# Zones: the high half of each batch's third zone formed on GpSimd in place of ScalarE

## The chip, the cores and the metric

The kernel runs on one core of a Trainium2 chip. The metric is the device time of one execution in microseconds; of the kernel before, three runs are at hand, with a median of 1853.0 us (1852.78 to 1854.95). Engines are named as the profile names them: PE is TensorE (PEld its weight loads), ACT is ScalarE, DVE is VectorE, POOL is GpSimd, SP is SyncE. A line number such as L2237 is a line of the kernel before.

## The reference, cut to the last layer

The reference applies eight residual layers to 32 batches of 128x128: an attention and a mixture, four times. The change lies in the last one alone, in which each batch is sent through three of eight "zones":

```python
def _L3_ffn_ref(x, W1, b1, W2, b2, Wa, Wb):      # called with _layernorm(x); x is (32, 128, 128)
    pooled = x.mean(axis=1)
    probs = jax.nn.softmax(jnp.tanh(pooled @ W1 + b1) @ W2 + b2, axis=-1)
    top_p, top_i = jax.lax.top_k(probs, 3)
    top_w = top_p / top_p.sum(axis=-1, keepdims=True)
    w = jnp.einsum('bk,bke->be', top_w, jax.nn.one_hot(top_i, 8, dtype=x.dtype))
    zone_outputs = jnp.zeros_like(x)
    for e in range(8):
        z = jax.nn.gelu(x @ Wa[e]) @ Wb[e]       # Wa: 128x512, Wb: 512x128
        zone_outputs = zone_outputs + z * w[:, e, None, None]
    return x + zone_outputs
```

## The kernel before, in words

The kernel works through the layers one after the other. The last, the function `zones` (L1994), first normalises and transposes the batches, picks three zones and three weights per batch, and then runs one block (from L2154) in which five engines work at once, each with its own straight, unrolled program, tied together by semaphores. That block is the one that the change edits.

It runs over 32 batches b with three zones k = 0, 1, 2 each; n = 3b + k counts the 96 zones, and "the third zone" is k = 2. Products are done in float16 pairs: a value is split into a high half (the value rounded to float16) and a low half (what the rounding left). One zone passes through these steps:

- **up** (PE, L2179 to L2187): four column blocks of three matmuls each, input times first weight matrix, into `h_ps[:, k]`; the last one raises `h_done`. `h_ps`, `h`, `h_hi` and `h_lo` have three places each, one per k.
- **Gelu** (ACT, L2234): `h` from `h_ps`, 128x512, raises `h_ready`. It waits for `h_done`, and for the low half of zone n-3, which read the same place of `h`.
- **high half** (ACT, L2237): `h_hi` = `h` times the zone's weight (a column of `w_all`), rounded to float16, raises `hi_ready`. It waits for its own Gelu and for `z_done` of zone n-3.
- **low half** (DVE, L2258): `h_lo` = `h` times weight minus `h_hi`, raises `lo_ready`.
- **down** (PE, L2189 to L2201): four times two matmuls, `h_hi` (L2197) and `h_lo` (L2199) against the second weight matrix, summed over the three zones in `z_ps[:, u]`, u = b % 2; raises `z_done`. It waits for `lo_ready` of its zone.

After the low half of k = 1, DVE also finishes the batch before (`finish`, L2243): two operations, L2248 and L2250, which add `z_ps` to `x` and write `o`; SP then stores it (L2269). POOL has no program in this block.

PE's order is written out by hand (L2207 to L2223): up runs two zones ahead, so that in turn n PE does up(n+2), then down(n). Which zone a batch takes is known only on the chip, so the weights' addresses are computed in PE's own registers: `addresses_up` and `addresses_down` do it for turn n right after down(n-1) has been issued, and once in two batches, after down of k = 0 of an odd batch, `zones_of` (L2158) first loads the packed zone numbers of the next two batches from SBUF. The loop is:

```python
for k in range(TOP):
    ahead = (b, 2, ...) if k == 0 else (b + 1, k - 1, ...)
    addresses_up(ahead[2])
    addresses_down(e[u][k])
    up(*ahead)
    down(b, u, k, e[u][k])
    if u == 1 and k == 0 and b + 1 < B:
        e_next = zones_of(b // 2 + 1)
```

`over_batches` (L85) calls an engine's `step` for b = 0 to 31; `wait` (L78) is a semaphore wait that is left out where its value is below 1.

Of the kernel before, what the change touches and what calls it, by code (L numbers as in the profile page):

```python
# [77 lines left out]
def wait(eng, sem, value):  # L78

    if isinstance(value, int) and value < 1:  # L80
        return
    eng.wait_ge(sem, value)


def over_batches(eng, step, n=B):  # L85

    for b in range(n):
        step(b, b % 2, n - 1)
# [731 lines left out]
def inverse_roots(nc, pool, m, ln_ready, at, pow_ready, done, cols):  # L820

    pool.wait_ge(ln_ready, at)
    nc.gpsimd.tensor_tensor(m["rstd"][:, cols], m["lnv"][:, 4, cols], m["lnv"][:, 5, cols], ALU.pow).then_inc(pow_ready, 1)
    pool.wait_ge(pow_ready, done + 1)
    nc.gpsimd.tensor_tensor(m["nmr"][:, cols], m["lnv"][:, 0, cols], m["rstd"][:, cols], ALU.mult).then_inc(pow_ready, 1)
# [1168 lines left out]
def zones(nc, m, a, out):  # L1994
# [3 lines left out]
    TOP, F = 3, 4  # L1998
# [3 lines left out]
    with ExitStack() as ctx:  # L2002
        def sb(n, shape, dt=F32):
            return ctx.enter_context(nc.sbuf_tensor(f"z_{n}", shape, dt))
# [4 lines left out]
        sem = Semaphores(nc, ctx, "z")  # L2009
# [13 lines left out]
        w_all = sb("w_all", [P, B * TOP])  # L2023
        h, h_hi, h_lo = sb("h", [P, TOP, F, P]), sb("h_hi", [P, TOP, F, P], F16), sb("h_lo", [P, TOP, F, P], F16)
# [8 lines left out]
        with nc.Block() as block:  # L2033

            @block.gpsimd
            def _(pool):
                inverse_roots(nc, pool, m, ln_ready, 1, pow_ready, 0, slice(28, B))

                def step(g, u, last=None):
                    pool.wait_ge(xn_ready, g + 1)  # L2040
                    x = m["x"][:, bass.ds(G * g, G), :]
                    nc.gpsimd.tensor_tensor(x, x, xn[:, u], ALU.add).then_inc(x_sum, 1)

                over_batches(pool, step, NG)
# [54 lines left out]
        with nc.Block() as block:  # L2099
# [50 lines left out]

        h_done, h_ready, hi_ready, lo_ready, z_done, x_ready, o_ready = (
            sem("h_done"), sem("h_ready"), sem("hi_ready"), sem("lo_ready"), sem("z_done"), sem("x_ready"), sem("o_ready"))
        stored = [sem("stored0"), sem("stored1")]
        with nc.Block() as block:  # L2154

# [69 lines left out]
            @block.scalar  # L2225
            def _(act):
                act.preload_act_table(ACT.Gelu_apprx_tanh)

                def step(b, u, last=None):
                    for k in range(TOP):  # L2230
                        n = TOP * b + k
                        act.wait_ge(h_done, n + 1)
                        wait(act, lo_ready, n - 2)
                        act.activation(h[:, k], h_ps[:, k], ACT.Gelu_apprx_tanh, scale=1.0 / WS).then_inc(h_ready, 1)  # L2234
                        act.wait_ge(h_ready, n + 1)
                        wait(act, z_done, n - 2)
                        act.activation(h_hi[:, k], h[:, k], ACT.Copy, scale=w_all[:, n:n + 1]).then_inc(hi_ready, 1)  # L2237

                over_batches(act, step)

            @block.vector
            def _(dve):
                def finish(b, u):  # L2243
                    dve.wait_ge(z_done, TOP * (b + 1))

                    wait(dve, stored[u], 8 * (b - u))
                    x = m["x"][:, b, :]
                    dve.scalar_tensor_tensor(x, z_ps[:, u, 0:D], 1.0 / WS, x, ALU.mult, ALU.add).then_inc(x_ready, 1)  # L2248
                    dve.wait_ge(x_ready, b + 1)
                    dve.scalar_tensor_tensor(o[:, u, :], z_ps[:, u, D:2 * D], 1.0 / WS, x, ALU.mult, ALU.add)\  # L2250
                        .then_inc(o_ready, 1)

                def step(b, u, last=None):
                    for k in range(TOP):
                        n = TOP * b + k
                        w = w_all[:, bass.ds(n, 1)]
                        dve.wait_ge(hi_ready, n + 1)
                        dve.scalar_tensor_tensor(h_lo[:, k], h[:, k], w, h_hi[:, k], ALU.mult, ALU.subtract).then_inc(lo_ready, 1)  # L2258
                        if k == 1 and not (isinstance(b, int) and b == 0):
                            finish(b - 1, 1 - u)  # L2260

                over_batches(dve, step)
                finish(B - 1, 1)
# [87 lines left out]
def program(nc, a, out):  # L2351

    with ExitStack() as ctx:
# [71 lines left out]
        def cuts(t, n=512):  # L2425
# [23 lines left out]
        attention(nc, m, "a3", 32, 4, 8, 0.5, False, False, True, "x", "sel4x2", 28,  # L2449
                  [(m["z_wa"], a["z_wa"]), (m["z_wb"], a["z_wb"])], m["z_in"], z_split)  # L2450
        zones(nc, m, a, out)


# [108 lines left out]
```

## Time and profile before

| what | value |
|---|---|
| median of 3 runs | 1853.0 us (1852.78 to 1854.95) |
| the profiled execution's own time | 1852.82 us |
| its span, first to last instruction | 1851.0 us |
| the block that is edited, within the span | from about 1704 us to 1848 us |
| PE busy | 1612.9 us (87%) |
| DVE busy | 1229.6 us (66%) |
| ACT busy | 1231.3 us (67%) |
| POOL busy | 485.2 us (26%) |
| mean granted TensorE clock, whole span | 0.938 |

The shares are averages over eight layers that have different limits; what counts here is the last 144 us. Matmuls overlap in PE's pipeline, so a matmul that is shown as 0.22 us long may follow the one before it by 0.06 us. The profile names a releaser for each wait from semaphore events; where an instruction has nothing left to wait for, the time can stand as "issue", or under the semaphore that was touched last.

### The profile page before, as it was taken

How to read it: one execution, taken by the hardware profiler on the slowest of the kernel's cores; microseconds unless marked ns; L12 is line 12 of the kernel's file. 1: busy time of each engine (PE TensorE's matmuls, PEld its weight loads, DVE VectorE, ACT ScalarE, POOL GpSimd, SP SyncE). 2: the span in 40 equal slices, each digit the busy share in tenths (PEclk: the TensorE clock that was granted, in tenths of full speed). 3: DMA queues.
4: the chain of work that ended last, by engine and by line, in shares of the span. 5: the costliest groups of instructions: out<-in, count | busy, mean ns of one | idle time of the engine just before them, and what ended most of it. 6: DMA issues, size and time to landing. Idle time of an engine off the chain costs nothing. (4 is left out here: it accounts for less than half of the span.)

```text
span 1851.0 us, 66760 instructions
## 1 busy us (share of the span) xinstructions
PE 1612.9 (87%) x27248; PEld 1253.9 (68%) x27248; DVE 1229.6 (66%) x3149; ACT 1231.3 (67%) x2296; POOL 485.2 (26%) x728
## 2 busy tenths in 40 slices
PE   2999868876776999989997999988889999996998
PEld 1888757762333788757775777754468778775887
DVE  3798657757224676544455787768858888875665
ACT  1899527764223788768884666655567888872888
POOL 2111226662004122258883111112311110012000
PEclk9999859997997999979998999999989999995999
DMA  7200000000001000000000000000020000000000
GB/s 275 61 3 3 2 1 2 2 2 0 3 3 57 15 3 3 3 2 2 2 2 1 3 3 3 2 2 2 2 93 3 3 3 3 3 3 1 16 18 18
DMA packets 18831, 29.04 MB, mean 16 GB/s; under 512 B 11467, under 2 KB 15964, under 8 KB 17381
## 3 DMA queue, kind: packets, MB, share of 16 engines
q1 hardware_dynamic: 18100, 21.96, 3.5%
q8 instruction: 222, 3.64, 0.8%
q10 hardware_dynamic: 432, 2.83, 0.4%
q14 instruction: 77, 0.62, 0.1%
HBM read 22.68 MB, written 2.10 MB: 13 GB/s over the span
## 5 line engine op out<-in xcount | busy, mean ns | idle before, releaser
L356 DVE TENSOR_REDUCE a_mx<-a_s 128x8 f16<-128x1024 f32 x320 | 391.3, 1223 | 159.3 <-PE a_s L670 159.2
L516 ACT ACTIVATE big<-a_s 128x1024 f32<-128x1024 f32 x256 | 262.8, 1026 | 51.4 <-PE a_s L684 48.5
L238 POOL COPY a_vx<-a_v 128x128 f32<-128x128 f32 (+1 forms) x128 | 35.4, 277 | 655.0 <-issue 620.7
L684 PE MATMUL a_s<-negident,a_mx 128*128 128x128 f16 x2560 | 198.2, 220 | 0.3 <-issue 0.3
L684 PEld LDWEIGHTS a_s<-negident,a_mx 128*128 128x128 f16 x2560 | 156.8, 99 | 22.3 <-issue 1.0
L1318 POOL TENSOR_TENSOR m_h_lo<-m_h,m_h_hi 128x512 f16<-128x512 f32 x128 | 145.7, 1159 | 40.6 <-PE m_z_ps L1266 25.6
L670 PE MATMUL a_s<-a_kst,a_qst 32*128 32x128 f16 x2560 | 128.2, 218 | 24.8 <-ACT big L516 16.2
L670 PEld LDWEIGHTS a_s<-a_kst,a_qst 32*128 32x128 f16 x2560 | 74.4, 93 | 95.5 <-issue 72.3
L698 PE MATMUL a_o<-big,a_vx 128*32 128x128 f32 x4096 | 138.3, 276 | 0.0
L522 ACT ACTIVATE a_u<-a_o 128x512 f32<-128x512 f32 x160 | 95.9, 599 | 59.3 <-PE a_o L698 59.2
L1209 DVE SCALAR_TENSOR_TENSOR x_all<-m_z_ps,m_wgt_s,x_all 128x128 f32<-128x128 f32 x256 | 72.2, 345 | 89.7 <-PE m_z_ps L1266 89.2
L678 PE MATMUL a_s<-a_qst,a_kst 32*128 32x128 f16 x2560 | 127.2, 217 | 0.3 <-DVE a_mx L356 0.3
L698 PEld LDWEIGHTS a_o<-big,a_vx 128*32 128x32 f32 x4096 | 104.0, 109 | 15.6 <-issue 6.0
L2258 DVE SCALAR_TENSOR_TENSOR z_h_lo<-z_h,z_w_all,z_h_hi 128x512 f16<-128x512 f32 x96 | 72.2, 752 | 56.0 <-ACT z_h_hi L2237 54.1
L1299 ACT ACTIVATE m_h<-m_h_ps,cols 128x512 f32<-128x512 f32 x128 | 85.5, 687 | 29.0 <-PE m_h_ps L1254 24.4
L707 PE MATMUL a_out<-mats,a_u 128*128 128x128 f32 x640 | 98.7, 277 | 3.0 <-issue 1.9
L506 ACT ACTIVATE a_kst<-a_stack 128x512 f16<-128x512 f32 x160 | 96.5, 603 | 3.6 <-PE a_stack L628 1.9
L1264 PE MATMUL m_z_ps<-pool,m_h_hi 128*128 128x128 f16 x512 | 89.9, 220 | 1.0 <-DVE x_all L1209 1.0
L1265 PE MATMUL m_z_ps<-pool,m_h_hi 128*128 128x128 f16 x512 | 89.8, 220 | 0.0
L1266 PE MATMUL m_z_ps<-pool,m_h_lo 128*128 128x128 f16 x512 | 89.8, 220 | 0.0
L1515 POOL TENSOR_TENSOR big<-e_h,big 128x512 f16<-128x512 f32 x64 | 77.2, 1206 | 47.9 <-ACT big L1648 47.9
L607 PE MATMUL a_in<-mats,a_xn 128*128 128x128 f32 x128 | 42.0, 328 | 49.9 <-DVE a_xn L292 48.2
(354 smaller groups left out, 5191.2 us busy)
## 6 DMA issues: line engine op xcount, KB each, us to landing
pool<-in_e_w SPq DMA_DIRECT2D x2, 2048.0 KB, 10.3
x_all<-in_x SPq DMA_DIRECT2D x4, 512.0 KB, 13.4
ctxT<-in_ctxT ACTq DMA_DIRECT2D x1, 2048.0 KB, 10.2
pool<-in_m_w SPq DMA_DIRECT2D x2, 1024.0 KB, 5.9
pool<-in_z_wa SPq DMA_DIRECT2D x1, 2048.0 KB, 7.9
pool<-in_z_wb SPq DMA_DIRECT2D x1, 2048.0 KB, 12.4
out<-z_o SPq DMA_DIRECT2D x32, 64.0 KB, 1.6
mats<-in_mats SPq DMA_DIRECT2D x1, 1472.0 KB
```

Source lines behind the costliest of these rows:

```text
L356: dve.tensor_reduce(mx[:, p % 2, :], s_ps[:, pair(p)].rearrange("p i j t -> p (i j) t"), AX.X, ALU.max).then_inc(mx_ready, 1)
L506: act.activation(kst[:, u, 4 * half:4 * half + 4, :], stack_ps[:], ACT.Copy).then_inc(kst_ready, 1)
L516: act.activation(pr[:, u if NH == 1 else p // 2, pair(p)], s_ps[:, pair(p)], ACT.Exp, scale=scale).then_inc(p_ready, 1)
L522: act.activation(u_sb[:], o_ps[:], ACT.Copy).then_inc(u_ready, 1)
L670: last = pe.matmul(s_ps[:, i, j, :], qst[r, u, c // SHARED, :], kst[r, u, c, :], start=first, stop=True, skip_group_check=True)
L678: pe.matmul(s_ps[:, i, j, :], kst[r, u, c, :], qst[r, u, c // SHARED, :], start=first, stop=False, skip_group_check=True)
L684: last = pe.matmul(s_ps[:, i, j, :], mx[:, p % 2, 4 * n + j:4 * n + j + 1].broadcast_to([P, P]), m["negident"][:], start=False, stop=True, ...
L698: last = pe.matmul(o_ps[W * i:W * i + W, jj, :], vx[:, u, h // 2 if differs else h, :], pr[:, u if NH == 1 else half, i, jj, :], start=Tru ...
L707: last = pe.transpose(out_ps[:, jj, :], u_sb[:, jj, :], m["mat"]["ident"])
L1264: pe.matmul(z_ps[:, e % 2, i, :], h_hi[:, e % 4, f, t], w2_hi[:, e, f, :], start=(f == 0), stop=False)
L1265: pe.matmul(z_ps[:, e % 2, i, :], h_hi[:, e % 4, f, t], w2_lo[:, e, f, :], start=False, stop=False)
L1318: nc.gpsimd.tensor_tensor(h_lo[:, e % 4, f, :], h[:, e % 2, f, :], h_hi[:, e % 4, f, :], ALU.subtract).then_inc(hlo_ready, 1)
```

## The change

For k = 2, ACT skips the high half. POOL gets a program in the block: for each batch it waits for the third zone's Gelu (`h_ready`) and for the down product that read the same place before (`z_done`), multiplies `h` by the weight into `h_hi`, and raises a new semaphore, `third_ready`. DVE waits for `third_ready` ahead of the third zone's low half, and the counts of `hi_ready`, which now rises twice a batch, are adapted.

```diff
+        third_ready = sem("third_ready")
...
                         act.activation(h[:, k], h_ps[:, k], ACT.Gelu_apprx_tanh, scale=1.0 / WS).then_inc(h_ready, 1)
+                        if k == TOP - 1:
+                            continue
                         act.wait_ge(h_ready, n + 1)
                         wait(act, z_done, n - 2)
                         act.activation(h_hi[:, k], h[:, k], ACT.Copy, scale=w_all[:, n:n + 1]).then_inc(hi_ready, 1)
...
+            @block.gpsimd
+            def _(pool):
+                def step(b, u, last=None):
+                    k = TOP - 1
+                    n = TOP * b + k
+                    pool.wait_ge(h_ready, n + 1)
+                    wait(pool, z_done, n - 2)
+                    nc.gpsimd.tensor_scalar(h_hi[:, k], h[:, k], w_all[:, n:n + 1], None, ALU.mult).then_inc(third_ready, 1)
+
+                over_batches(pool, step)
...
-                        dve.wait_ge(hi_ready, n + 1)
+                        if k == TOP - 1:
+                            dve.wait_ge(third_ready, b + 1)
+                        else:
+                            dve.wait_ge(hi_ready, (TOP - 1) * b + k + 1)
                         dve.scalar_tensor_tensor(h_lo[:, k], h[:, k], w, h_hi[:, k], ALU.mult, ALU.subtract).then_inc(lo_ready, 1)
```

## Rows read from the trace of the kernel before

**Rows 1.** Windows: stretch in us; its length; busy us per engine (instructions); granted clock; DMA

```profile
1748.76:1757.52 8.76, 8.42 (x123) 7.55 (x120) 5.46 (x11) 7.88 (x13) 0.00 (x0) 1.00 0.06 17
```

**Rows 2.** Waits, 1704 to 1851 us: who waited for whom, total us, times, longest

```profile
DVE z_h_lo L2258 <- ACT z_h_hi L2237: 54.1, 69, 4.7
ACT z_h L2234 <- PE zp_h_ps L2186: 11.4, 18, 1.8
...
PE zp_h_ps L2184 <- ACT z_h L2234: 6.5, 15, 0.6
...
PE zp_z_ps L2197 <- DVE z_h_lo L2258: 0.7, 2, 0.5
```

**Rows 3.** Timeline, PE: start us, length us; first matmuls of up and down blocks

```profile
1716.83 0.22 PE L2184 MATMUL zp_h_ps<-z_xs,pool 128*128 128x128 f16 x1
...
1718.24 0.23 PE L2184 MATMUL zp_h_ps<-z_xs,pool 128*128 128x128 f16 x1
...
1720.25 0.27 PE L2197 MATMUL zp_z_ps<-pool,z_h_hi 128*128 x1
...
1720.99 0.23 PE L2184 MATMUL zp_h_ps<-z_xs,pool 128*128 128x128 f16 x1
...
1722.91 0.23 PE L2184 MATMUL zp_h_ps<-z_xs,pool 128*128 128x128 f16 x1 [0.41 <-ACT z_h L2234]
```

**Rows 4.** Timeline, ACT, the same batches: Gelu and high half of zones 8, 9

```profile
1717.70 0.60 ACT L2234 ACTIVATE z_h<-zp_h_ps 128x512 f32<-128x512 f32 x1
1718.33 0.72 ACT L2237 ACTIVATE z_h_hi<-z_h,z_w_all 128x512 f16<-128x512 f32 x1
1719.12 0.60 ACT L2234 ACTIVATE z_h<-zp_h_ps 128x512 f32<-128x512 f32 x1
```

**Rows 5.** Timeline, DVE: low halves of zones 6, 7, 8, 9, 12 and 14

```profile
1716.42 0.75 DVE L2258 SCALAR_TENSOR_TENSOR z_h_lo<-z_h,z_w_all,z_h_hi 128x512 f16<-128x512 f32 x1 [1.32 <-ACT z_h_hi L2237]
1717.75 0.75 DVE L2258 SCALAR_TENSOR_TENSOR z_h_lo<-z_h,z_w_all,z_h_hi 128x512 f16<-128x512 f32 x1 [0.58 <-ACT z_h_hi L2237]
...
1719.08 0.75 DVE L2258 SCALAR_TENSOR_TENSOR z_h_lo<-z_h,z_w_all,z_h_hi 128x512 f16<-128x512 f32 x1
1720.50 0.75 DVE L2258 SCALAR_TENSOR_TENSOR z_h_lo<-z_h,z_w_all,z_h_hi 128x512 f16<-128x512 f32 x1 [0.67 <-ACT z_h_hi L2237]
...
1725.17 0.75 DVE L2258 SCALAR_TENSOR_TENSOR z_h_lo<-z_h,z_w_all,z_h_hi 128x512 f16<-128x512 f32 x1 [1.16 <-ACT z_h_hi L2237]
...
1727.83 0.75 DVE L2258 SCALAR_TENSOR_TENSOR z_h_lo<-z_h,z_w_all,z_h_hi 128x512 f16<-128x512 f32 x1
```

**Rows 6.** Groups of POOL instructions by shape, whole span: busy us, mean ns; idle before

```profile
L1318 POOL TENSOR_TENSOR m_h_lo<-m_h,m_h_hi 128x512 f16<-128x512 f32 x128 | 145.7, 1159 | 40.6 <-PE m_z_ps L1266 25.6 <-DVE m_wgt L1191 11.7 <-ACT m_h_hi L1304 3.2
...
L238 POOL COPY a_vx<-a_v 128x128 f32<-128x128 f32 x96 | 27.8, 290 | 603.0 <-issue 568.8 <-PE a_o L698 29.2 <-DVE a_v L348 5.1
...
L243 POOL CAST big<-a_mT 128x128 f16<-128x128 f32 x32 | 9.4, 293 | 84.7 <-ACT a_mT L531 84.7
...
L238 POOL COPY a_vx<-a_v 128x64 f32<-128x64 f32 x32 | 7.6, 237 | 51.9 <-issue 51.9
```

**Rows 7.** Timeline: a POOL start behind ACT, an ACT start behind POOL

```profile
621.00 0.37 ACT L531 ACTIVATE a_mT<-a_out,cols 128x128 f32<-128x128 f32 x1
...
621.43 0.29 POOL L243 CAST big<-a_mT 128x128 f16<-128x128 f32 x1 [2.38 <-ACT a_mT L531]
...
806.50 1.15 POOL L1318 TENSOR_TENSOR m_h_lo<-m_h,m_h_hi 128x512 f16<-128x512 f32 x1
...
807.74 0.69 ACT L1299 ACTIVATE m_h<-m_h_ps,cols 128x512 f32<-128x512 f32 x1 [0.42 <-POOL m_h_lo L1318]
```

**Rows 8.** Timeline, hashed mixture: a DVE low half beside a POOL operation

```profile
1268.02 0.69 DVE L1869 SCALAR_TENSOR_TENSOR s_hs_lo<-s_hs,s_hs_hi 128x512 f16<-128x512 f32 x1
...
1268.40 1.33 POOL L1808 TENSOR_TENSOR s_hr_lo<-s_hr,s_hr_hi 128x512 f16<-128x512 f32 x1 [6.52 <-ACT s_hr_hi L1915]
```

**Rows 9.** Chain that ended last, its end: start us, us, what

```profile
1845.38 0.72 ACT z_h_hi L2237
```

## The prediction

> **What bounds the kernel now.** I read the busy times by window first, only for the block that is edited, since the shares of the whole span mix eight layers. Two batches take 8.76 us at the full clock (granted 1.00, the 2.4 GHz level), with PE busy for 8.42 us, ACT for 7.88, DVE for 5.46 and POOL not at all [rows 1]. So POOL is free, and ACT, which the change relieves, is nearly as full as PE. That invites the thought that ACT sets the pace.
>
> The waits speak against it [rows 2]. DVE waits 54.1 us for the high half, but DVE has time to spare. What matters is PE: for the low half ahead of a down product it waits 0.7 us in the whole block, and ACT itself waits 11.4 us for PE. The one row against this is PE's wait of 6.5 us for ACT's Gelu (L2234). It can't be a real one. The up product of zone 12 starts at 1722.91 after 0.41 us of idle time [rows 3]; the Gelu that frees its place is that of zone 9, which began at 1719.12 and took 0.60 [rows 4], so it had been over for 3.2 us. What does lie ahead of that up product in the code is the loading of the zone numbers and the addresses in PE's registers.
>
> So I followed one place of the three-place buffers round its loop in the timelines. Third zone, zone 8 to zone 11: up starts at 1716.83 and the next up in the same place at 1720.99 [rows 3], 4.16 us. Between them: Gelu starts at 1717.70 (0.87 after the start of up), the high half at 1718.33 [rows 4], the low half at 1719.08, over at 1719.83 [rows 5]; 1.16 us later comes the next up, while down of zone 8 starts at 1720.25, 0.42 us behind the low half. Those 1.16 us are PE's issuing of that down product and, behind it, the register work for the next addresses. First zone: its low halves start at 1716.42, 1720.50 and 1725.17 [rows 5], steps of 4.08 and 4.67 us; the long step is the one with the loading of zone numbers. Their sum is 8.75 us, the period [rows 1]. **The block runs at the pace of the first zone's loop**: up, Gelu, high half, low half, register work, up. ACT's share in that loop is latency, not load.
>
> The third zone's loop goes along at the same period (1719.08 to 1727.83 is 8.75 us [rows 5]) but needs less, because no zone numbers are loaded in it: 4.16 us in one step; in the other at least the 4.08 of the first zone's plain step and by its own row 4.16. Its need is thus 8.16 to 8.32 us, and its slack 0.43 to 0.59 us in two batches, **0.21 to 0.30 us a batch**.
>
> **The change, part by part.**
>
> *32 high halves of 0.72 us leave ACT* (23.0 us of busy time). Nothing comes of it. The Gelu behind the removed one, of zone 9, starts 0.88 us after its up product does, as that of zone 8 did with 0.87 [rows 3, 4]; so ACT was not late even with the copy. The first zone's loop, which sets the pace, keeps its own high half on ACT. No DMA is issued by what moves.
>
> *32 operations come to POOL*, whose program holds nothing else here (0 instructions [rows 1]), so they queue behind nothing. The trace of before has no multiplication by a column on POOL. From below: copy and cast, which read one tensor as it does; 237 ns at 64 columns and 290 at 128 make 0.83 ns a column, and the cast to float16 takes 293 at 128 [rows 6], so 293 + 384 x 0.83 = 612 ns at 512 columns. From above: the two-tensor operation of this size, 1159 ns, or 1.33 us beside a busy DVE [rows 6, 8]. I take 0.70 us: one tensor is read, so the cast is nearest, with a tenth of a microsecond put on for the scalar, which is an estimate. Neither end allows a gain: even at 0.61 the third zone's loop gets no shorter than now (next item), and it does not set the pace.
>
> *The waits around it.* On ACT, Gelu's end (1718.30) to the start of the low half (1719.08) is 0.78 us [rows 4, 5]. On POOL it is 0.06 us from ACT's end to POOL's start, the operation, and 0.09 us from POOL's end to the next engine [rows 7]: 0.15 us plus the operation. The third zone's loop gets longer by the operation less 0.63 us: 0.07 at 0.70, -0.02 at 0.61, 0.53 at 1.16, 0.70 at 1.33. Its wait on POOL for `z_done` is long met. Behind DVE's new wait stand the low half and then the next batch's first low half, 1.4 us later (1719.08, 1720.50 [rows 5]), which takes 0.75 us of that; so the delay reaches the first zone only through PE's order, once the slack is used up.
>
> *POOL beside DVE.* POOL would start at 1718.36, when the low half of zone 7 (1717.75 to 1718.50 [rows 5]) has 0.14 us to go. Rows 8 show such a pair: POOL started 0.31 us before DVE's end and took 1.33 us instead of 1.16, so it lost 0.17 of the 0.31. In proportion, 0.08 us is lost here: the delay becomes 0.15 us at 0.70, still under 0.21. The Trainium skill has a rule on this that speaks against the change ("SBUF — State Buffer", Who interferes with whom): a DVE instruction with two SBUF inputs and a GpSimd one that reads SBUF exclude each other, and the second blocks in full until the first is done. By that, the loss would be the whole 0.14 and the delay 0.21, at the lower edge of the slack; the sum stays at nothing, but a slower operation is forgiven less. Rows 8 agree in kind and show half the loss.
>
> *The end.* The last third zone has no PE work above it: its high half lies on the chain that ended last [rows 9]. There the delay counts in full, once: 0.07 to 0.15 us. One more semaphore to clear costs nothing, as the clears come once.
>
> **The sum**: 0 from ACT, 0 for 32 delays under the slack, +0.15 at the end. The profiled execution would go from 1852.82 to about 1853.0 (its span of 1851.0 with the 1.8 us around it); it lies 0.2 under the median of 1853.0, so against the median I forecast **1853.2 us, no change**.
>
> **The rivals.**
>
> *POOL becomes the bound of the third zone's loop (slower).* If the operation runs nearer the two-tensor one, each microsecond over the slack counts 32 times, as the third zone's loop then sets the pace. At 1.16 us: 0.53 less 0.21 to 0.30 is 0.23 to 0.32, times 32 is 7 to 10 us, up to 13 with the loss beside DVE: 1860 to 1866. At 1.33: 0.40 to 0.49, so 13 to 16 us: 1866 to 1869. It decides from an operation of 0.84 to 0.93 us (0.76 to 0.85 with the loss); 0.2% (3.7 us, about what a measurement of this kernel can tell from no change) is passed some 0.12 us above that. For it: no row shows this operation. Against: all of POOL's one-tensor rows run at 0.83 ns a column. 28%.
>
> The Trainium skill ("GPSIMD Engine Reference", Elementwise — side-by-side cycle accounting) gives 769 ns for 512 elements of a tight loop; by that the delay would be 0.14 us, or 0.22 with the loss beside DVE, at the edge of the slack, and the sum 0 to 1 us. No run here shows it.
>
> *ACT was the limit after all (faster).* If the 6.5 us that PE is shown to wait for Gelu [rows 2] were real and went, the time would be 1846.5. Against it stands the Gelu that was over 3.2 us before, and the first zone's loop, which the change doesn't touch. 5%.
>
> *No change* is the forecast: 67%.
>
> **How the numbers follow.** The chances are those of the three cases: 5% faster, 67% within 0.2%, 28% slower. The range goes up to 1862, an operation of some 1.16 us, and down to 1851.0, the forecast less the spread that the runs show (2.2 us between the lowest and the highest). Left out are a POOL operation slowed beyond that, some 12%, and the faster case.
>
> **What would show it.** In the profile after: 32 POOL operations in the block, of 0.6 to 0.8 us; ACT down by 23 us there and idle ahead of Gelu for PE; first-zone low halves still alternating between 4.08 and 4.67 us; the third zone's low half later by at most 0.2 us; PE's wait ahead of L2197 still near nothing. Wrong is: a POOL operation of 0.9 us or more, waits of PE for `z_h_lo` in every even batch, and third zones spaced 4.4 us or more throughout. A two-batch period under 8.7 us would say that ACT was on the path.

## The result: slower by 1.1%

The changed kernel takes 1875.4 us (median of 4 runs, 1868.9 to 1876.2) against 1852.9 us of the kernel before (4 runs on the same chip, 1852.0 to 1855.0): a ratio of 1.0112, 95% interval 1.0088 to 1.0136. The forecast was 1853.2 with a range up to 1862, so the time lies outside it, in the direction of the first rival and beyond that rival's dearest case (1869).

The profiled execution took 1875.59 us, its span is 1873.8. In the kernel after, the high half on GpSimd is L2251, those left on ScalarE L2240, the low half L2275, Gelu L2235, up L2185 to L2187, down L2198 and L2200.

First the groups of instructions in the block, by shape (busy us, mean ns | idle time before them, and its releaser):

```profile
L2275 DVE SCALAR_TENSOR_TENSOR z_h_lo<-z_h,z_w_all,z_h_hi 128x512 f16<-128x512 f32 x96 | 70.8, 751 | 77.8 <-POOL z_h_hi L2251 55.9 <-ACT z_h_hi L2240 20.8
L2235 ACT ACTIVATE z_h<-zp_h_ps 128x512 f32<-128x512 f32 x96 | 57.3, 597 | 56.2 <-PE zp_h_ps L2187 56.2
L2251 POOL TENSOR_SCALAR z_h_hi<-z_h,z_w_all 128x512 f16<-128x512 f32 x32 | 50.0, 1564 | 125.3 <-PE zp_z_ps L2200 107.5 <-ACT z_h L2235 17.8
L2240 ACT ACTIVATE z_h_hi<-z_h,z_w_all 128x512 f16<-128x512 f32 x64 | 46.2, 722 | 2.1
```

ScalarE did give up a third of its high halves (64 left, 46.2 us), and all that it got for it is waiting: 56.2 us ahead of Gelu for PE, where it was 11.4 [rows 2]. The row that decides is the third: **1564 ns for one multiplication on GpSimd**, where 700 were forecast and 1330 was the dearest price considered.

What that does to the third zone is seen in the timeline of batch 8 (start us, length us; zone 26), engine by engine:

```profile
1749.89 0.23 PE L2185 MATMUL zp_h_ps<-z_xs,pool 128*128 128x128 f16 x1 [0.17 <-issue]
...
1753.87 0.28 PE L2198 MATMUL zp_z_ps<-pool,z_h_hi 128*128 x1 [0.47 <-DVE z_h_lo L2275]
...
1755.04 0.23 PE L2185 MATMUL zp_h_ps<-z_xs,pool 128*128 128x128 f16 x1 [0.34 <-issue]
```

```profile
1750.77 0.60 ACT L2235 ACTIVATE z_h<-zp_h_ps 128x512 f32<-128x512 f32 x1 [0.39 <-PE zp_h_ps L2187]
```

```profile
1751.46 1.56 POOL L2251 TENSOR_SCALAR z_h_hi<-z_h,z_w_all 128x512 f16<-128x512 f32 x1 [3.42 <-PE zp_z_ps L2200]
1756.61 1.56 POOL L2251 TENSOR_SCALAR z_h_hi<-z_h,z_w_all 128x512 f16<-128x512 f32 x1 [3.58 <-PE zp_z_ps L2200]
```

```profile
1750.42 0.75 DVE L2275 SCALAR_TENSOR_TENSOR z_h_lo<-z_h,z_w_all,z_h_hi 128x512 f16<-128x512 f32 x1 [0.58 <-ACT z_h_hi L2240]
...
1753.06 0.75 DVE L2275 SCALAR_TENSOR_TENSOR z_h_lo<-z_h,z_w_all,z_h_hi 128x512 f16<-128x512 f32 x1 [1.36 <-POOL z_h_hi L2251]
```

Gelu ends at 1751.37, GpSimd starts 0.09 us later and ends at 1753.02, VectorE starts 0.04 us after that. The low half ends at 1753.81, and PE, which has stood idle for 0.47 us, starts down at 1753.87: 0.06 us behind it, where 0.42 us lay between the two before. The loop from up to up in the same place takes 5.15 us (1749.89 to 1755.04) in place of 4.16 [rows 3]. With a GpSimd operation above 0.9 us and third zones 5.15 us apart, where 4.4 was named as the limit, two of the prediction's signs of being wrong are there. The third is a PE that waits for the low half, and now it does:

```profile
PEld zp_z_ps L2198 <- DVE z_h_lo L2275: 14.2, 28, 2.0
...
PE zp_z_ps L2198 <- DVE z_h_lo L2275: 9.1, 17, 1.8
```

In the view of waits this was 0.7 us [rows 2]. Two batches now take 10.04 us, with ScalarE busy for 6.34 of them and GpSimd for 3.12; in the windows (columns as in [rows 1], which had 8.76):

```profile
1751.23:1761.27 10.04, 8.75 (x121) 7.52 (x120) 5.43 (x11) 6.34 (x11) 3.12 (x2) 1.00 0.05 16
```

The granted clock is 1.00 in both, so it plays no part. And the chain that ended last runs through GpSimd in every second batch; two of its pieces (start us, us):

```profile
1791.81 1.57 POOL z_h_hi L2251
...
1801.86 1.57 POOL z_h_hi L2251
```

Of the 22.8 us between the two profiled executions, 2.3 lie ahead of the block: its first matmul starts at 1706.53 where it started at 1704.26, after layers whose code is the same. The other 20.5 us are the block's. Medians can hide such a shift too: over all chips used here, the kernel before was seen between 1847.6 and 1856.6 us, and the one run of the changed kernel at 1868.9 lies 6.3 us under the lowest of the other three; from where in that run it came, no profile shows.

### The profile page after: what moved, and what is told of

It reads as the page before. It is cut to its first block and busy times, and to the rows that moved or that the text cites. A ratio compares the mean times of both kernels' runs of the same rounds, so it can differ in the third digit from the quotient of the medians.

```text
span 1873.8 us, 66762 instructions
## 1 busy us (share of the span) xinstructions
PE 1621.3 (87%) x27248; PEld 1254.7 (67%) x27248; DVE 1226.9 (65%) x3149; ACT 1208.6 (64%) x2264; POOL 535.2 (29%) x760
## 5 line engine op out<-in xcount | busy, mean ns | idle before, releaser
L2275 DVE SCALAR_TENSOR_TENSOR z_h_lo<-z_h,z_w_all,z_h_hi 128x512 f16<-128x512 f32 x96 | 70.8, 751 | 77.8 <-POOL z_h_hi L2251 55.9
L2235 ACT ACTIVATE z_h<-zp_h_ps 128x512 f32<-128x512 f32 x96 | 57.3, 597 | 56.2 <-PE zp_h_ps L2187 56.2
```

## The experiments

The theory after the result was still that of loops: the block's period is that of its longest loop, with the term for GpSimd put right. The open questions were whether the operation itself is so dear or something beside it makes it so, whether its duration is all that matters, and whether the loops are what the prediction said. The edits that cast, that multiply two tensors and that put the first zone on GpSimd are shown against the kernel after, the others against the kernel before. For comparing periods, each kernel's low half of zone 24 and of zone 84 is quoted, ten periods of two batches apart. For the kernels before and after these are:

```profile
1742.79 0.75 DVE L2258 SCALAR_TENSOR_TENSOR z_h_lo<-z_h,z_w_all,z_h_hi 128x512 f16<-128x512 f32 x1 [1.29 <-ACT z_h_hi L2237]
...
1830.50 0.75 DVE L2258 SCALAR_TENSOR_TENSOR z_h_lo<-z_h,z_w_all,z_h_hi 128x512 f16<-128x512 f32 x1 [1.12 <-ACT z_h_hi L2237]
```

```profile
1749.09 0.75 DVE L2275 SCALAR_TENSOR_TENSOR z_h_lo<-z_h,z_w_all,z_h_hi 128x512 f16<-128x512 f32 x1 [0.26 <-ACT z_h_hi L2240]
...
1849.69 0.75 DVE L2275 SCALAR_TENSOR_TENSOR z_h_lo<-z_h,z_w_all,z_h_hi 128x512 f16<-128x512 f32 x1 [0.17 <-ACT z_h_hi L2240]
```

So the period is 8.77 us before and 10.06 after.

### What the operation costs alone

Behind the zones block comes another one, with GpSimd alone (`flat` and `low` are 512 columns of `h` and of `h_hi`, `wide` another 512 of `h`, `w0` is the first column of `w_all`):

```diff
+        with nc.Block() as block:
...
+            @block.gpsimd
+            def _(pool):
...
+                for cols in (128, 256, 512):
+                    c(nc.gpsimd.tensor_scalar(low[:, 0:cols], flat[:, 0:cols], w0, None, ALU.mult))
+                for cols in (128, 256, 512):
+                    c(nc.gpsimd.tensor_scalar(low[:, 0:cols], flat[:, 0:cols], 2.0, None, ALU.mult))
+                for cols in (128, 256, 512):
+                    c(nc.gpsimd.tensor_copy(low[:, 0:cols], flat[:, 0:cols]))
+                c(nc.gpsimd.tensor_scalar(wide, flat, w0, None, ALU.mult))
+                c(nc.gpsimd.tensor_tensor(low, flat, w0.broadcast_to([P, 512]), ALU.mult))
+                c(nc.gpsimd.tensor_tensor(wide, flat, w0.broadcast_to([P, 512]), ALU.mult))
```

Expected: 

> The kernel before, with a row of GpSimd operations put alone behind the zones block, where no other engine works: the multiplication by a column at 128, 256 and 512 columns, by an immediate, the plain cast, and two products with a broadcast operand. If the operation itself is dear, the column form takes about 1.56 us at 512 columns here too, and the cast 0.61. If VectorE beside it stretched it to 1.56, it takes 0.6 to 0.8 alone. If the fetch of the column is what costs, the immediate form takes 0.6 to 0.7 and the column form 1.5. The whole kernel gets some 15 us longer by the added row, which is not the question.

Measured: 1864.6 us in the one run that was taken, 11 us above the median of before; only the durations count here. The groups on GpSimd in that stretch, by shape (busy us, mean ns | idle before); L2285 multiplies by a column, L2287 by an immediate, L2289 casts, L2291 is a product with the column broadcast:

```profile
L2285 POOL TENSOR_SCALAR z_h_hi<-z_h,z_w_all 128x512 f16<-128x512 f32 x1 | 1.6, 1562 | 0.1
...
L2287 POOL TENSOR_SCALAR z_h_hi<-z_h 128x512 f16<-128x512 f32 x1 | 1.5, 1487 | 0.1
L2291 POOL TENSOR_TENSOR z_h_hi<-z_h,z_w_all 128x512 f16<-128x512 f32 x1 | 1.0, 1038 | 0.1
...
L2285 POOL TENSOR_SCALAR z_h_hi<-z_h,z_w_all 128x256 f16<-128x256 f32 x1 | 0.9, 922 | 0.1
...
L2285 POOL TENSOR_SCALAR z_h_hi<-z_h,z_w_all 128x128 f16<-128x128 f32 x1 | 0.6, 614 | 159.0 <-PEq L2276 159.0
L2289 POOL CAST z_h_hi<-z_h 128x512 f16<-128x512 f32 x1 | 0.6, 613 | 0.1
```

With every other engine idle it takes 1562 ns, as in the block. So nothing beside it stretches it. The column as such costs little (1562 against 1487 with an immediate). What costs is the pace: (1562 - 922) / 256 = 2.5 ns a column. Why the pace is what it is, no run shows. The cast came out at 613 ns, the prediction's 612. And the same product written as a product of two tensors, the second one the column broadcast, takes 1038 ns: reading a broadcast column as a second tensor is cheaper here than the form that is made for a scalar.

### The same way over GpSimd with a shorter operation

```diff
-                    nc.gpsimd.tensor_scalar(h_hi[:, k], h[:, k], w_all[:, n:n + 1], None, ALU.mult).then_inc(third_ready, 1)
+                    nc.gpsimd.tensor_copy(h_hi[:, k], h[:, k]).then_inc(third_ready, 1)
```

Expected: 

> As after, but GpSimd only casts the third zone's Gelu to float16; the weight is left out of the high half (the low half takes what is left). Loop theory: the operation takes 0.61 us, the third zone's loop is no longer than before, the two-batch period is 8.75 us and the time 1853 to 1854. Rival, that the way over GpSimd costs (semaphores, sharing with VectorE) and not the duration: near 1875.

Measured: 1852.5 us (10 runs) against 1853.7 of before on that chip, ratio 0.9990, interval 0.9980 to 0.9999. The group on GpSimd, and the low halves ten periods apart (the one between, of zone 25, is used further down):

```profile
L2251 POOL CAST z_h_hi<-z_h 128x512 f16<-128x512 f32 x32 | 20.0, 623 | 134.5 <-PE zp_z_ps L2200 116.7 <-ACT z_h L2235 17.7
```

```profile
1744.77 0.75 DVE L2275 SCALAR_TENSOR_TENSOR z_h_lo<-z_h,z_w_all,z_h_hi 128x512 f16<-128x512 f32 x1 [1.29 <-ACT z_h_hi L2240]
...
1746.10 0.75 DVE L2275 SCALAR_TENSOR_TENSOR z_h_lo<-z_h,z_w_all,z_h_hi 128x512 f16<-128x512 f32 x1 [0.58 <-ACT z_h_hi L2240]
...
1832.67 0.75 DVE L2275 SCALAR_TENSOR_TENSOR z_h_lo<-z_h,z_w_all,z_h_hi 128x512 f16<-128x512 f32 x1 [1.20 <-ACT z_h_hi L2240]
```

The period is 8.79 us, as before. The detour, its semaphores and the relief of ScalarE together are worth no more than the 0.2% that the interval spans; the duration is what counts.

### A product of two tensors in its place

```diff
-                    nc.gpsimd.tensor_scalar(h_hi[:, k], h[:, k], w_all[:, n:n + 1], None, ALU.mult).then_inc(third_ready, 1)
+                    nc.gpsimd.tensor_tensor(h_hi[:, k], h[:, k], w_all[:, n:n + 1].unsqueeze(2).broadcast_to([P, F, P]),
+                                            ALU.mult).then_inc(third_ready, 1)
```

Expected: 

> As after, but GpSimd's operation is a product of two tensors, the second one the weight's column broadcast. Loop theory: at 1.16 to 1.27 us the delay is 0.53 to 0.64 us, less the slack of 0.21 to 0.30, times 32: 7 to 14 us, 1860 to 1867. Rival, that any arithmetic on GpSimd takes the 1.56 us: 1875.

Measured: 1857.6 us against 1853.1, ratio 1.0021, interval 1.0010 to 1.0033; the operation took 1041 ns in the mean, so the time lies under the expected 1860 to 1867, which were worked out from 1.16 us and more. The low halves:

```profile
1743.19 0.75 DVE L2276 SCALAR_TENSOR_TENSOR z_h_lo<-z_h,z_w_all,z_h_hi 128x512 f16<-128x512 f32 x1 [0.80 <-ACT z_h_hi L2240]
...
1833.17 0.75 DVE L2276 SCALAR_TENSOR_TENSOR z_h_lo<-z_h,z_w_all,z_h_hi 128x512 f16<-128x512 f32 x1 [0.71 <-ACT z_h_hi L2240]
```

Period 9.00 us. This and the kernel after give the third loop's own need. The delay is read from Gelu's end to the start of the low half, which was 0.78 us before [rows 4, 5]. In this kernel, zone 26:

```profile
1744.47 0.60 ACT L2235 ACTIVATE z_h<-zp_h_ps 128x512 f32<-128x512 f32 x1
```

```profile
1746.21 0.75 DVE L2276 SCALAR_TENSOR_TENSOR z_h_lo<-z_h,z_w_all,z_h_hi 128x512 f16<-128x512 f32 x1 [0.41 <-POOL z_h_hi L2251]
```

That is 1.14 us, a delay of 0.36; in the kernel after it is 1.69 (1751.37 to 1753.06), a delay of 0.91. 9.00 - 2 x 0.36 = 8.28, and 10.06 - 2 x 0.91 = 8.24. The two agree, and the slack, (8.77 - 8.26) / 2, is about 0.25 us a batch, inside the 0.21 to 0.30 that was read from the trace of before.

### The first zone on GpSimd

```diff
-                        if k == TOP - 1:
+                        if k == 0:
                             continue
...
-                    k = TOP - 1
+                    k = 0
                     n = TOP * b + k
...
-                        if k == TOP - 1:
+                        if k == 0:
                             dve.wait_ge(third_ready, b + 1)
                         else:
-                            dve.wait_ge(hi_ready, (TOP - 1) * b + k + 1)
+                            dve.wait_ge(hi_ready, (TOP - 1) * b + k)
```

Expected: 

> The high half of the first zone, not of the third, goes to GpSimd. Loop theory: that loop has no slack, so the operation less 0.63 us counts in full in each batch: 0.93 x 32 = 30 us, 1882 to 1884, with a two-batch period of 10.6 us. Rival, that it doesn't matter which zone is delayed: 1875 as after.

Measured: 1882.6 us, ratio 1.0152, interval 1.0135 to 1.0168. The same operation in another zone costs 29 us and not 22. The low halves:

```profile
1751.73 0.75 DVE L2275 SCALAR_TENSOR_TENSOR z_h_lo<-z_h,z_w_all,z_h_hi 128x512 f16<-128x512 f32 x1 [3.10 <-POOL z_h_hi L2251]
...
1857.60 0.75 DVE L2275 SCALAR_TENSOR_TENSOR z_h_lo<-z_h,z_w_all,z_h_hi 128x512 f16<-128x512 f32 x1 [3.01 <-POOL z_h_hi L2251]
```

Period 10.59 us: 8.77 plus 2 x 0.91, the delay as measured above, is 10.59, so the first zone's loop has no slack. The rival that PE's stream of matmuls holds the plain turn, and not the loop, does not fit the next row, up of zone 27:

```profile
1753.55 0.23 PE L2185 MATMUL zp_h_ps<-z_xs,pool 128*128 128x128 f16 x1 [0.17 <-issue]
```

It comes 1.07 us after the end of zone 24's low half (1752.48), although PE stood idle for 0.17 us just before it. In the kernel before it is 1.06 us (1743.54 to 1744.60), with matmuls nearly all the way. So this time belongs to what PE does behind the wait for the low half: by the code, issuing the down product and the register work.

### No high half for the third zone at all

```diff
+                        if k == TOP - 1:
+                            continue
                         act.wait_ge(h_ready, n + 1)
...
-                        dve.wait_ge(hi_ready, n + 1)
+                        if k == TOP - 1:
+                            dve.wait_ge(h_ready, n + 1)
+                        else:
+                            dve.wait_ge(hi_ready, (TOP - 1) * b + k + 1)
...
+                pool.memset(h_hi[:, TOP - 1], 0.0)
```

(The last line stands in an earlier block of the layer.)

Expected: 

> The kernel before without any high half for the third zone (its place holds zeros; the low half takes the whole product): ScalarE loses 23 us and nothing comes in their place; the third zone's loop is 0.75 us shorter. Loop theory: the first zone's loop keeps the pace, period 8.75 us, 1852 to 1853 (0.75 us less at the end). Rival, that ScalarE's load was a limit: up to 6.5 us less, 1846.

Measured: 1853.9 us against 1853.7, ratio 0.9995, interval 0.9984 to 1.0005, period 8.78 us (low halves at 1745.92 and 1833.69). ScalarE loses 23 us of work, the third zone's loop loses ScalarE's step, and no time is gained. No way of taking this step off ScalarE could have brought more: nothing. (The loop gets shorter by less than the step: the low half of zone 26 starts 0.65 us after Gelu's end, 1747.79 to 1748.44, since VectorE is still at the second zone's low half and at `finish`.) PE's wait ahead of up that the view of waits puts on Gelu is even a little longer, 7.9 us where it was 6.5 [rows 2]:

```profile
PE zp_h_ps L2185 <- ACT z_h L2235: 7.9, 16, 0.6
```

### Shortening the loop that sets the pace

Three kernels tried to go the other way. In the first, VectorE forms the high half of the first zone:

```diff
+                        if k == 0:
+                            continue
                         act.wait_ge(h_ready, n + 1)
...
-                        dve.wait_ge(hi_ready, n + 1)
+                        if k == 0:
+                            dve.wait_ge(h_ready, n + 1)
+                            wait(dve, z_done, n - 2)
+                            dve.tensor_scalar(h_hi[:, k], h[:, k], w, None, ALU.mult).then_inc(first_ready, 1)
+                            dve.wait_ge(first_ready, b + 1)
+                        else:
+                            dve.wait_ge(hi_ready, (TOP - 1) * b + k)
```

Expected: 

> The kernel before, with the first zone's high half formed on VectorE ahead of its low half; ScalarE keeps the other two. VectorE took 0.43 us for a multiplication of this size in the hashed mixture. Loop theory: from Gelu's end to the low half 0.5 us in place of 0.78, so the loop that sets the pace is 0.26 us a batch shorter and the period falls from 8.75 to the second and third zone's need of 8.2 to 8.3: 7 to 9 us less, 1844 to 1846. Rival, that PE's own work or ScalarE's load sets the period: 1853.

In the second, the zone numbers are loaded ahead of the down product; the third does both:

```diff
-                        down(b, u, k, e[u][k])
                         if u == 1 and k == 0 and b + 1 < B:
                             e_next = zones_of(b // 2 + 1)
+                        down(b, u, k, e[u][k])
```

Expected of the second: 

> The kernel before, with the loading of the next zone numbers (once in two batches) moved from behind the first zone's down product to ahead of it, where PE's issuing waits for the low half anyway and the up product is still running. Loop theory: the long step of the first zone's loop (4.67 us) shrinks towards the plain one (4.08) by what is hidden, 0.3 to 0.6 us in two batches; the period falls from 8.75 to between 8.2 and 8.45 and the time by 5 to 9 us, to 1844 to 1848. Rival, that the loading then delays the down product by as much: no change, 1853.

Expected of the third: 

> As e7_load_ahead, with the first zone's high half on VectorE as well. Loop theory: with the loading gone from the path all three loops need 8.16 to 8.3 us in two batches and shortening the first alone gives little: within 2 us of e7_load_ahead. Rival, that the turn with the loading is bound by PE's own issuing: the gain of e6_first_dve (2.3 us against before) comes on top.

| kernel | median us (before on the same chip) | ratio, 95% interval | low half of zones 24, 84 at | two-batch period |
|---|---|---|---|---|
| first zone on VectorE | 1850.8 (1853.1) | 0.9987, 0.9977 to 0.9997 | 1742.80, 1829.45 | 8.67 us |
| loading ahead | 1850.0 (1852.6) | 0.9984, 0.9975 to 0.9993 | 1742.86, 1829.36 | 8.65 us |
| both | 1849.8 (1852.6) | 0.9983, 0.9973 to 0.9993 | 1741.17, 1827.29 | 8.61 us |

All three are a little faster than the kernel before (the intervals end just under 1; and 16 periods that are shorter by 0.10 to 0.16 us make 1.6 to 2.6 us). But the first two were expected to gain 5 to 9: here the loop theory promised too much. The third was rightly expected within 2 us of the second, and its rival, a gain on top, is out.

In the first kernel the step itself got shorter, about as expected: from Gelu's end (1742.24) to the low half (1742.80) it is 0.56 us, where 0.5 was expected. What it ran into is the second zone's loop, which the prediction had not followed. Ups of zones 27 and 28 in the kernel before:

```profile
1744.60 0.23 PE L2184 MATMUL zp_h_ps<-z_xs,pool 128*128 128x128 f16 x1
...
1745.94 0.22 PE L2184 MATMUL zp_h_ps<-z_xs,pool 128*128 128x128 f16 x1
```

The same two, and zone 25's low half, with the first zone on VectorE:

```profile
1744.76 0.22 PE L2185 MATMUL zp_h_ps<-z_xs,pool 128*128 128x128 f16 x1
...
1746.17 0.23 PE L2185 MATMUL zp_h_ps<-z_xs,pool 128*128 128x128 f16 x1
```

```profile
1744.36 0.75 DVE L2267 SCALAR_TENSOR_TENSOR z_h_lo<-z_h,z_w_all,z_h_hi 128x512 f16<-128x512 f32 x1 [0.81 <-ACT z_h_hi L2240]
```

Before, up of zone 27 came 1.41 us after up of zone 26 (1743.19), held by the first zone's low half, and up of zone 28 came 1.34 us later. Now these times are 1.33 (from 1743.43) and 1.41: what was gained in one turn is lost in the next, where up of zone 28 starts 1.06 us after the end of the second zone's low half (1745.11). That is the same 1.06 us as in the first zone's loop before. The second zone's loop is thus nearly as long as the first's, and not the 8.2 to 8.3 us of the expectation.

In the second kernel, the first matmuls of the turn with the loading are these (up of zone 29, down of zone 27, up of zone 30):

```profile
1747.52 0.23 PE L2184 MATMUL zp_h_ps<-z_xs,pool 128*128 128x128 f16 x1
...
1748.33 0.27 PE L2197 MATMUL zp_z_ps<-pool,z_h_hi 128*128 x1
...
1749.29 0.23 PE L2184 MATMUL zp_h_ps<-z_xs,pool 128*128 128x128 f16 x1
```

From up to down it is 0.81 us, where a plain turn had 0.68 (1718.24 to 1718.92 in the trace of before): moved ahead, the loading holds the down product back. From up to up the turn takes 1.77 us, hardly less than the 1.84 of before (1747.44 to 1749.28); a plain turn takes 1.33 (down to down, 1718.92 to 1720.25). That the order of PE's own issuing (addresses, up, loading, down, addresses) holds this turn fits these times and the fact that doing both brought no more than one; PE's register instructions are not among the rows, so this last part is argued, not shown.

## Why the prediction was wrong

- **What bounds the block: right for what the change does, and not complete.** The first zone's loop has no slack for a delay (10.59 us when it is delayed), the third has 0.25 us, ScalarE's load doesn't matter (nothing gained without the step). But the second zone's loop lies close behind the first's, so that shortening the first alone gains 0.1 us in two batches. The named releaser of PE's wait, Gelu, was rightly not believed: the wait stayed where Gelu was relieved.
- **32 high halves leave ScalarE, worth nothing: right**, shown by the kernel without that high half.
- **The price of the operation on GpSimd: wrong, and this is the step that failed.** "I take 0.70 us: one tensor is read, so the cast is nearest" is the term; it measured 1.56 us, alone as in the block. The bound "From above: the two-tensor operation of this size" was none, since the operation with a scalar is the slower form: 1562 ns against 1038 for the same product written with two tensors. So the first rival's mechanism came true, at a price beyond its dearest case. Counting the tensors that an operation reads was the wrong measure of nearness; the rows of before hold copies, casts and two-tensor operations on GpSimd, and none of them was a multiplication by a scalar.
- **The waits around it: right in size.** 0.09 us in and 0.04 out were measured in batch 8, 0.13 together where 0.15 was taken. With 1.56 us in place of 0.70 the prediction's own sum gives a delay of 0.93, less the slack of 0.21 to 0.30 is 0.63 to 0.72, times 32 is 20 to 23, and once more 0.93 at the end: 21 to 24 us, 1874 to 1877; the median is 1875.4. With the delay of 0.91 and the slack of 0.25 that the runs showed it is 22, and the block grew by 20.5.
- **The loss beside VectorE, 0.08 us: not seen.** In the kernel after, the pair doesn't meet: the low half of zone 25 is over at 1751.17, GpSimd starts at 1751.46. In the kernel with the cast it does meet. GpSimd's row there:

```profile
1746.70 0.62 POOL L2251 CAST z_h_hi<-z_h 128x512 f16<-128x512 f32 x1 [4.00 <-PE zp_z_ps L2200]
```

  VectorE's low half of zone 25 runs until 1746.85, 0.15 us into it, and the cast takes 0.62 us where it took 0.61 alone. The Trainium skill's rule ("SBUF — State Buffer", Who interferes with whom), by which the second of the two is blocked in full, would have made it 0.76, an estimate. That holds for this short overlap alone: in the kernel before, a VectorE multiplication of the hashed mixture (L1867) that started at 1260.80, 0.08 us behind a GpSimd operation of 1.16 us, took 1.37 us where 0.43 is usual.
- **The chances.** The slower case had 28% and was priced up to 1.33 us an operation. The range ended at 1862, an operation of 1.16 us, because of the same false bound; a row with no like in the trace called for an open end.
- The sentence of the Trainium skill ("GPSIMD Engine Reference", Elementwise — side-by-side cycle accounting) on 769 ns for 512 elements of a tight loop gives a best case; this operation took twice that, 1562 ns.

## What to carry to other kernels

Before a step is moved to another engine, the price of that very operation on that engine is needed; an operation of another class, even one that reads more, need not be a bound, and a handful of the real ones in a stretch where nothing else runs settles it. Where engines hand work round in a ring with a few buffers, busy shares don't tell what is worth relieving: follow one buffer from its first use to its next, compare all the loops, and count what a longer step costs only above that loop's slack, but then in every turn. A step that can be delayed without harm is not one whose removal helps, and a step that sets the pace helps only as far as the next loop.

## What the runs showed of the hardware that was not expected

- A multiplication by a scalar on GpSimd runs at 2.5 ns a column (614, 922 and 1562 ns at 128, 256 and 512 columns), against 0.8 for a cast (289 and 613 ns at 128 and 512). At 512 columns it takes 1.5 times what the same product takes with the scalar broadcast as a second tensor (1038 ns). The type written makes no difference: 1038 ns to float16 and to float32 alike, and 1562 for both with a scalar.
- VectorE's form of it, 128x512 from float32 to float16, took 484 ns in the kernel that used it for the first zone, a third of GpSimd's time.
